# Rotary products of a batch's second head group issued at the batch border instead of inside its first group

### Which function is being tuned?

```python
h = _layernorm(x) * (1 + ca) + sa
kv_c = h @ W_kvd + b_kvd                      # 512 -> 128
q_c = h @ W_qd + b_qd                         # 512 -> 384
keys_c, values = heads(kv_c @ W_ku + b_ku, 128), heads(kv_c @ W_vu + b_vu, 128)
keys_r = _apply_rope(heads(kv_c @ W_kr + b_kr, 64))
queries_c = heads(q_c @ W_qu + b_qu, 128)
queries_r = _apply_rope(heads(q_c @ W_qr + b_qr, 64))
scores = (concat(queries_c, queries_r) . concat(keys_c, keys_r)) / sqrt(192), causal
x = x + ga * ((softmax(scores) @ values) @ W_o + b_o)
h = _layernorm(x) * (1 + cb) + sb
base = h @ base_w.T + base_b
gate = the two largest of softmax(h @ router_w.T + router_b), normalised
x = x + gb * (base + 2 * sum_e gate_e * (h @ lora_A_e) @ lora_B_e)
```

### What was edited?

The key products and the first query half of a batch's second group (n = 4b+1) leave its first group. For later batches they stand between the second and third base product of the border, for the first batch behind `shiftT` in the setup. The second query half moves within the first group from head 2 of the interleave to head 1. The sums on GpSimd and the high parts of the queries on ScalarE move along: the key sum to the border, the query sum to the first head's scores, the high parts of the queries ahead of the last score of the second stretch. In the setup the second load of `wr` is issued earlier, at the fourteenth of the sixteen heads. Groups other than a batch's first are as before.

```diff
@@ -511,6 +511,9 @@
             query(0)
             query(1)
             shiftT()
+            spin(1, KK, 0)
+            spin(1, KK, 1)
+            spin(1, QQ, 0)
             pe.wait_ge(bias_ev, 1)
             for i in range(NT):
                 score(0, i)
@@ -528,9 +531,7 @@
                     query(h0 + 2)
                     for i in range(NT):
                         score(1, i, after_y=True)
-                    spin(n + 1, KK, 0)
-                    spin(n + 1, KK, 1)
-                    spin(n + 1, QQ, 0)
+                    spin(n + 1, QQ, 1)
                 elif not last:
                     score(1, 0)
                     score(1, 1)
@@ -563,11 +564,11 @@
                     pe.wait_ge(ln_xn, pl.at("xn"))
                     feature(0)
                 score(2, 1)
-                if not last:
+                if not first and not last:
                     spin(n + 1, QQ, 1)
-                elif more:
+                elif last and more:
                     feature(1)
-                else:
+                elif last:
                     project(0)
                 turn(1, 2)
                 score(2, 2)
@@ -690,8 +691,13 @@
                         three(sk[t][:, :], [hT[:, hl, c, tok] for hl in (HI, LO)], [basew[:, hl, c, :] for hl in (HI, LO)], c == 0, False)
                     nc.tensor.matmul(sk[t][:, :], selr[:, :], brow[:, 0:HID], start=False, stop=False, skip_group_check=True)
 
-                for t in range(NT - 1):
-                    base(t)
+                base(0)
+                base(1)
+                if more:
+                    spin(n0 + NG + 1, KK, 0)
+                    spin(n0 + NG + 1, KK, 1)
+                    spin(n0 + NG + 1, QQ, 0)
+                base(2)
                 pe.wait_ge(mid_gated, pl.at("batch") + 1)
                 for k in range(2):
                     ps = m_bank()
@@ -743,6 +749,11 @@
 
             def wr_load(n):
                 sp.dma_start(wr[:, :, :, :].bitcast(F32), wr_d[n % NG]).then_inc(wr_in, 16)
+
+            def after_spin(n):
+
+                sp.wait_ge(m_full, told["spin", QQ, n, 1])
+                wr_load(n + 1)
 
             for h in range(NH):
                 sp.wait_ge(m_free, pl.at("m", 1))
@@ -763,6 +774,8 @@
                     sp.wait_ge(stg_out[0], stored[EARLY + 3])
                     sp.wait_ge(stg_out[1], stored[EARLY + 2])
                     wr_load(0)
+                if h == 13:
+                    after_spin(0)
                 if h in (2, 3):
                     sp.wait_ge(wps_out[h % 2], 16)
                     wp_load(h % 2)
@@ -783,11 +796,6 @@
 
                 sp.wait_ge(m_full, told["query", n])
                 wp_load(n + 2)
-
-            def after_spin(n):
-
-                sp.wait_ge(m_full, told["spin", QQ, n, 1])
-                wr_load(n + 1)
 
             def after_project(n):
 
@@ -807,7 +815,6 @@
                 sp.wait_ge(stg_out[k], total[k])
             sp.wait_ge(zeroed, 1)
             sp.dma_start(brow[0:2, :].bitcast(F32), row_d).then_inc(brow_in, 16)
-            after_spin(0)
             after_query(0)
             after_query(1)
             for k in (0, 1):
@@ -998,6 +1005,7 @@
             query(0)
             query(1)
             pl.done("shiftT")
+            pl.done("spin", "spin", "spin")
             for i in range(NT):
                 score(0, i)
 
@@ -1012,7 +1020,7 @@
                     query(h0 + 2)
                     for i in range(NT):
                         score(1, i)
-                    pl.done("spin", "spin", "spin")
+                    pl.done("spin")
                 elif not last:
                     score(1, 0)
                     score(1, 1)
@@ -1047,14 +1055,17 @@
                 score(2, 1)
                 if not last:
                     spun(n + 1, KK)
+                if not first and not last:
                     pl.done("spin")
-                elif not more:
+                elif last and not more:
                     pl.done("project")
                 turn(2)
                 if last and more:
                     feature(2, 0)
                 turn(3)
                 score(2, 2)
+                if first:
+                    spun(n + 1, QQ)
                 score(2, 3)
                 if not first and not last:
                     pl.done("project")
@@ -1771,10 +1789,11 @@
             spin_sum(0, KK)
             gate_store(1)
             spin_sum(0, QQ)
+            spin_sum(1, KK)
             for i in range(NT):
                 normalise(0, i)
 
-            def group(n, last, more):
+            def group(n, first, last, more):
 
                 normalise(1, 0)
                 normalise(1, 1)
@@ -1782,9 +1801,11 @@
                 if last and more:
                     rstd_of(0, NT)
                     pl.done("normed")
-                if not last:
+                if not first and not last:
                     spin_sum(n + 1, KK)
                 normalise(1, 3)
+                if first:
+                    spin_sum(n + 1, QQ)
 
                 normalise(2, 0)
                 normalise(2, 1)
@@ -1811,7 +1832,7 @@
             def batch(b, more):
                 n0 = NG * b
                 for g in range(NG):
-                    group(n0 + g, g == NG - 1, more)
+                    group(n0 + g, g == 0, g == NG - 1, more)
                 if more:
                     spin_sum(n0 + NG, KK)
                     spin_lo(n0 + NG, KK, 0)
@@ -1835,6 +1856,8 @@
                 nc.gpsimd.tensor_tensor(midg.rearrange("p t (e r) -> p t e r", r=R), mid[:, :, 0:NE * R].rearrange("p t (e r) -> p t e r", r=R),
                                         gate, ALU.mult).then_inc(mid_gated, 1)
                 pl.done(*["gate_step"] * GATE_STEPS)
+                if more:
+                    spin_sum(n0 + NG + 1, KK)
                 for t in range(NT):
                     pool.wait_ge(y_mul, pl.at("y", Y0 + 1))
                     nc.gpsimd.tensor_tensor(xn[:, t, :], xn[:, t, :], acc[:, t, :], ALU.add).then_inc(y_done, 1)
```

### What does the profiler show before the change?

One profiled execution on the slowest core, in us unless ns is written; L12 is line 12 of the kernel. 1 busy time (PEld: TensorE's weight loads), 2 busy tenths in 40 slices (PEclk: granted clock), 3 DMA queues, 4 the chain that ended last, 5 costly groups with the idle time before them and its releaser, 6 DMA issues.

```text
span 2136.3 us, 31379 instructions
## 1 busy us (share of the span) xinstructions
PE 2037.1 (95%) x10860; PEld 1702.6 (80%) x10860; DVE 1402.4 (66%) x4061; ACT 850.8 (40%) x2155; POOL 824.3 (39%) x905
## 2 busy tenths in 40 slices
PE   5979999999999999999999999999999999999987
PEld 2447888888878888788888888788888888788876
DVE  4546666666666667676676666766666766766654
ACT  2324433344433444244333444334442544344431
POOL 2114434354244442444343542444424543444422
PEclk9989999999999999999999999999999999999997
DMA  8976553655656553575536555555535655365541
GB/s 325 386 250 166 150 143 129 188 141 152 179 164 160 130 169 104 180 178 149 144 131 192 133 153 178 163 161 144 162 105 183 175 156 166 120 196 133 151 143 60
DMA packets 115749, 352.20 MB, mean 165 GB/s; under 512 B 14066, under 2 KB 14226, under 8 KB 113544
## 3 DMA queue, kind: packets, MB, share of 16 engines
q1 hardware_dynamic: 112440, 339.08, 54.8%
q0 software_dynamic: 3152, 11.10, 1.3%
HBM read 220.03 MB, written 29.43 MB: 117 GB/s over the span
## 4 chain that ended last, share of the span: by engine, by line
PE 77%; DVE 10%; ACT 5%; DMA 3%; POOL 3%; issue 1%; SPq 0%; POOLq 0%; DVEq 0%; ACTq 0%
PE mb L311 15%; PE mb L313 15%; PE mb L312 15%; PE mb L417 5%; PE sk L311 5%; PE sk L313 5%; PE sk L312 5%; PE sk L406 3%; PE sk L405 3%; DVE pT L1249 2%; ACT pr L931 2%; PE mb L483 1%; DMA acc<-in_wmod 1%; DVE sk L1232 1%; DVE acc L1296 1%
## 5 line engine op out<-in xcount | busy, mean ns | idle before, releaser
L1719 POOL TENSOR_TENSOR pr<-pr,rsm 128x128 f32<-128x128 f32 (+3 forms) x512 | 368.4, 720 | 926.7 <-DVE rsm L1243 921.2
L931 ACT ACTIVATE pr<-sk,nb 128x128 f32<-128x128 f32 (+3 forms) x512 | 269.9, 527 | 446.4 <-DVE nb L1235 445.9
L1249 DVE TENSOR_TENSOR pT<-mb,pT 128x128 fp32r<-128x128 f32 (+3 forms) x512 | 236.8, 484 | 50.7 <-ACT pT L938 48.1
L1232 DVE CUSTOM_DVE_ANT_0 sk<-sk,cst 128x128 f32<-128x128 f32 (+3 forms) x512 | 249.0, 486 | 25.2 <-PE sk L406 25.2
L938 ACT ACTIVATE pT<-mb 128x128 fp32r<-128x128 f32 (+3 forms) x512 | 204.6, 437 | 106.1 <-PE mb L417 96.5
L417 PE MATMUL mb<-cst,pr 128*128 128x128 f32 x1280 | 208.2, 279 | 15.4 <-DVE qa L1178 9.0
L311 PE MATMUL sk<-kvT,qa 128*128 128x128 f32 (+3 forms) x512 | 192.9, 377 | 28.9 <-DVE pT L1249 13.5
L1178 DVE SCALAR_TENSOR_TENSOR qa<-mb,qbias,qa 128x512 fp32r<-128x512 f32 x128 | 95.2, 748 | 152.6 <-ACT qa L893 152.6
L417 PEld LDWEIGHTS mb<-cst,pr 128*128 128x128 f32 x1280 | 151.5, 142 | 37.9 <-DVE qa L1178 15.1
L1714 POOL TENSOR_TENSOR rr<-rr 128x512 fp32r<-128x512 f32 x124 | 161.1, 1320 | 28.9 <-ACT rr L926 28.9
L313 PE MATMUL sk<-kvT,qa 128*128 128x128 f32 (+3 forms) x512 | 167.5, 327 | 0.0
(11 more groups left out here) (214 smaller groups left out, 4912.2 us busy)
## 6 DMA issues: line engine op xcount, KB each, us to landing
kk<-rr SPq DMA_DIRECT2D x256, 256.0 KB, 4.7
wvo<-wvo_d SPq DMA_DIRECT2D x32, 2048.0 KB, 8.1
wp<-wp_d SPq DMA_DIRECT2D x129, 384.0 KB, 4.6
q<-rr SPq DMA_DIRECT2D x256, 128.0 KB, 3.7
wr<-wr_d SPq DMA_DIRECT2D x33, 768.0 KB, 5.8
xn<-in_x SPq DMA_DIRECT2D x16, 1024.0 KB, 10.6
pT<-base_d SPq DMA_DIRECT2D x8, 2048.0 KB, 8.0
rr<-in_heads_w SPq DMA_DIRECT2D x16, 576.5 KB, 7.8
```

The source lines that it names most:

```text
L931: nc.scalar.activation(pr[:, j % 2, o:o + w], sk[i][:, 0:w], ACT.Exp, bias=nb[:, j % 2, i:i + 1], scale=-1.0, accum_out=sm[:, j % 2, i:i + ...
L1232: nc.vector.tensor_tensor_reduce(ps, ps, maskt[:, S - w:S], -SCALE, 3.0e38, ALU.add, ALU.min, nmx[:, j % 2, i:i + 1]).then_inc(s_min, 1)
L1249: nc.vector.tensor_tensor(pTv[:, LO, at[0], at[1]], mb[pl.slot("m")][:, 0:w].rearrange("p (k n) -> p k n", n=P), pTv[:, HI, at[0], at[1]], ...
L1719: nc.gpsimd.tensor_tensor(pr[:, j % 2, o:o + w], pr[:, j % 2, o:o + w], rsm[:, j % 2, i:i + 1].broadcast_to([P, w]), ALU.mult).then_inc(p_ ...
```

### How long did it take before?

| what | value |
|---|---|
| time, median of 3 runs | 2127.28 us (2120.99 to 2128.0) |
| profiled execution, its own time | 2138.11 us |
| span of the profile | 2136.3 us |
| TensorE matmul (PE) busy | 2037.1 us, 95% |
| VectorE (DVE) busy | 1402.4 us, 66% |
| ScalarE (ACT) busy | 850.8 us, 40% |
| GpSimd (POOL) busy | 824.3 us, 39% |
| mean granted TensorE clock | 0.979 of full speed |
| chain that ended last, by engine | PE 77%, DVE 10%, ACT 5%, DMA 3%, POOL 3% |

### What was predicted before the run?

TensorE, busy 95% of the span, was taken as the bound, with gains only in its idle time and the slow clock behind it. 2127 - 6.5 (setup) - 8 (waits) gave about 2113 us, between 2084 and 2130.

### What happened to the run time?

Change in run time: +0.99%.

| what | before | after |
|---|---|---|
| time, median of 4 runs each | 2127.64 us (2120.99 to 2132.48) | 2148.42 us (2143.47 to 2153.01) |
| profiled execution, its own time | 2138.11 us | 2143.47 us |
| mean granted TensorE clock there | 0.979 | 0.983 |

The ratio is 1.0099, with a 95% interval from 1.006 to 1.0138: about 21 us slower. The profiled executions lie only 5 us apart, because the one of before drew a lower clock than most; so the traces are compared stretch by stretch, and not by their spans.

A forecast was written before the change was run, and what follows sets the result against it.

The forecast's parts named there:

- The products' move to the border sums to nothing: Fifteen matmuls, 3.6 us, go from a batch's first group to the border, TensorE full there too; nothing over seven batches.
- The low parts come only slightly sooner while TensorE arrives as before; about 1 us less wait per batch: First group's end: TensorE's 1.70 us wait for the next score shrinks about 1 us per batch, 8 us in all.
- The strongest way to the other side: nothing between the turns and scores, ScalarE with both pairs of high parts in one head, 2 us more of waiting per first group: Rival, first group's second and third head: TensorE waits 2 us more per first group, about 2137 us; slower given 0.14.
- The clock's loss mostly stays: Behind the first group's wait, usually ten microseconds at a clock of 0.69, a 3.1 us loss, would mostly remain.
- 6 to 7 us in the setup: First batch's setup: 3.6 us of products fill the last pack transfer's 4.67 us, plus 3 us from shorter slow clock.

### Why was the prediction wrong?

It forecast 2113 us, faster; the kernel became 1.0% slower, 2148.4 against 2127.6 us.

**The main cause.** A batch's first group ends in a wait for the transfers that bring the next group's rotary rows (four for a head, 768 KB in all; the last one that the next score waits for, a key transfer, has 256 KB). The change let them be issued about 4 us sooner. The bulk loads that SyncE had issued ahead of them were not through any sooner: the 768 KB load of query weights was issued 2.0 to 2.7 us sooner, but landed 27.6 to 29.4 us after the group's start, against 26.6 to 28.6 us before. So the transfers met the tail of the bulk loads. The key transfer took 6.1 to 8.1 us to land instead of 4.7 us, and TensorE, which came to it 2.0 us sooner than before, waited 1.2 to 3.1 us. With that one load issued behind the transfers, and nothing else altered, the key transfer landed in 4.7 us again, the wait was gone, and the changed kernel took 2119.5 us, 0.5% below the kernel before: the contention was worth 1.5% by the two ratios to before, and 28.9 us by the medians. Of this, 13.9 us is idle time (46.2 less 32.3 us of TensorE's waits from the second batch on) and about 13 us the clock (an estimate: 0.981 against 0.987 on average, times some 2130 us); these 27 us account for nearly all of the 28.9 us. In the kernel before the change, the same move of the load left the wait at 1.7 us and gave 0.3%, so the later load is not worth as much by itself.

The Trainium skill (DMA: Bandwidth & Descriptors, "Queues, rings and completion order") says that each transfer engine consumes a hardware queue's descriptors in ring order. The trace agrees as far as it goes: all of these were issued by SyncE, and the key transfers behind the bulk loads took 6.1 us or more, while those with the load moved away kept their 4.7 us. The landing did not keep that order: in one batch the next key transfer was issued 1.9 us later and landed 0.9 us sooner.

**"The products' move to the border sums to nothing."** The price was right: each border grew by 3.4 us. The refund was not. The first group gave back 2.5 us where it did best in both kernels (39.9 against 42.3 us), and nothing where the key transfer came latest: the first group of the sixth batch took 44.7 us, against 43.8 us before. Once the contention was taken away it gave back 3.9 us (38.4 against 42.3 us where before had no fall of the clock).

**"The low parts come only slightly sooner while TensorE arrives as before; about 1 us less wait per batch."** Both halves failed, measured from the group's start. The transfers were issued 4 us sooner and TensorE came 2.0 us sooner. The step that failed is the landing: the wait was reckoned from when the transfers are issued, as if the time from issue to landing stayed at 4.7 us whatever else the queues held. It became 6.1 to 8.1 us, and the wait, forecast at 0.7 us, was 2.0 us on average. The diff alone told of the danger. The load of the weights is issued when the second query half is done; with fifteen matmuls taken out ahead of it that half is done sooner. So this load and the transfers behind it are issued sooner, while the input load of a megabyte that stands ahead of them lands no sooner (25.0 to 26.1 us after the group's start, against 24.7 to 26.7 us before).

**"The strongest way to the other side: nothing between the turns and scores, ScalarE with both pairs of high parts in one head, 2 us more of waiting per first group."** This is what also happened, and it was held too unlikely. TensorE got two new idle stretches, 1.0 to 1.3 us ahead of a context and 0.9 us ahead of the next score, 13.6 us over seven batches. From before to after that is about what the idle time grew by (13.2 us); the wait for the key transfer, which should have gone and paid for it, stayed. The two stretches were still there when the load was moved, and the kernel was then faster than before: they stand in place of the old 2.4 us at the end of the group (0.7 and 1.7 us). With the second query half left in its old place the first of them shrank to 0.8 us or less, the key transfer again took 4.5 to 4.8 us, and the kernel took 2140.9 us. What the second stretch hangs on was not tested.

**"The clock's loss mostly stays."** Right in kind: the clock fell behind the wait in five of seven batches before and in six of seven after. What this is worth stays open. With TensorE kept busy by throwaway products in that wait, the clock stayed full behind it and the first groups took some 10 us less in all, but the time fell by only 0.4%, inside the overlap of the intervals.

**"6 to 7 us in the setup."** With the first batch's part alone the kernel took 0.16% less, 3.4 us, with an interval from 8 us less to 1 us more. So neither 6 to 7 us nor nothing is ruled out; the traces of the two kernels lie 5.0 us apart at the end of the first batch's first group. The moved products do run in the wait for the last key transfer, which shrank from 5.6 to 1.9 us, and the slow clock right behind it is gone. But that transfer landed 2.5 us later, so the first group began only 0.2 us sooner: the gain came in that group's last head (8.9 against 14.1 us), where the wait for the next group's first score and the fall of the clock behind it are gone.

### What carries over to other kernels?

When work is moved, list the transfers whose issue hangs on it, and look at what the queues hold at the new moment of issue: a transfer that the next product needs belongs ahead of a bulk load that nobody needs yet. A duration from issue to landing read in one order holds only for that order's backlog. A filler taken out of an in-order interleave should be costed as the wait that it was covering, not as its own duration.

### What did the hardware show that was not expected?

The same key transfer of 256 KB landed in 4.5 to 4.8 us with the 768 KB load out of its way, also where that load had been issued 4.2 us ahead of it into nearly empty queues, and in 6.1 to 8.1 us with that load and a 384 KB load still under way at its issue.

The spread of this kernel goes with the clock: 44 runs of the kernel before ranged from 2122.8 us at a mean clock of 0.988 to 2146.1 us at 0.975. A straight line through them falls by about 2.0 us for each 0.001 of clock. By this estimate the runs of the changed kernel lie 13 us above the kernel before at the same clock, those with the load behind the transfers 4 us below it, and those of the kernel before with the same move of the load 1 us above it; so the order of the kernels is not the clock's alone. The same wait of 1.7 us at the same place was followed by a fall in five of seven batches of the profiled execution, and not in the other two.
